# A gate computed with tanh in place of silu, and the clearing of the attention sum moved from VectorE to GpSimd

## The edit

The gate is written as z (1 + tanh z), where z is half of the mixed expert output: the routing weights are halved where they are made (the denominator is 2e + 2), and silu(2z) = z (1 + tanh z). ScalarE applies tanh, and VectorE gets one more instruction, (tanh z + 1) * z. The clearing of a slot of `acc` goes from VectorE to GpSimd, at the end of its list for the step; it waits for the product that reads the slot. The adding of the output projection waits on a new semaphore for it. GpSimd's first clearing is eight of 128x512 in place of one of 128x4096.

```diff
             dve.wait_ge(exp_ready, 1)
-            link(nc.vector.tensor_scalar(i1[:, :], m2[:, :], 1.0, None, ALU.add))
+            link(nc.vector.tensor_scalar(i1[:, :], m2[:, :], 2.0, 2.0, ALU.mult, ALU.add))
             link(nc.vector.reciprocal(wt[:, 0, :], i1[:, :]))
...
-            nc.gpsimd.memset(acc[:, :, :], 0.0).then_inc(acc_zero, 1)
+            for j in range(STEPS):
+                nc.gpsimd.memset(acc[:, j, :], 0.0).then_inc(acc_clear, 1)
...
+            def clear(c, i):
+                j = (i - LAG) % STEPS
+                pool.wait_ge(gated, 2 * c + 2)
+                close_wait(pool, passed)
+                nc.gpsimd.memset(acc[:, j, :], 0.0).then_inc(acc_clear, 1)
...
                     norm(it, i, 3)
+                if c is not None:
+                    clear(c, i)
...
-            def silu(c):
+            def tanh(c):
                 act.wait_ge(mixed, 2 * c + 2)
-                nc.scalar.activation(yg[0][:, :], yg[1][:, :], ACT.Silu).then_inc(silu_done, 1)
+                nc.scalar.activation(yg[0][:, :], yg[1][:, :], ACT.Tanh).then_inc(tanh_done, 1)
...
             def accumulate(it, i):
+                dve.wait_ge(acc_clear, (it // KV_HEADS) * STEPS + i + 1)
                 dve.wait_ge(wo_done, count(it, i) + 1)
...
             def gate(b, j):
                 c = b * STEPS + j
-                dve.wait_ge(silu_done, c + 1)
+                dve.wait_ge(tanh_done, c + 1)
+                nc.vector.scalar_tensor_tensor(out=yg[0][:, :], in0=yg[0][:, :], scalar=1.0, in1=yg[1][:, :],
+                                               op0=ALU.add, op1=ALU.mult).then_inc(gated, 1)
                 dve.wait_ge(acc_added, count(b * KV_HEADS + KV_HEADS - 1, j) + 1)
+                dve.wait_ge(gated, 2 * c + 1)
                 nc.vector.tensor_tensor(yg[0][:, :], yg[0][:, :], acc[:, j, :], ALU.mult).then_inc(gated, 1)
                 dve.wait_ge(xo_loaded, 16 * c + 16)
-                dve.wait_ge(gated, 2 * c + 1)
+                dve.wait_ge(gated, 2 * c + 2)
                 nc.vector.tensor_tensor(xo[:, :], xo[:, :], yg[0][:, :], ALU.add).then_inc(out_ready, 1)
-                nc.vector.memset(acc[:, j, :], 0.0).then_inc(gated, 1)
```

More of the change, by code:

```diff
@@ L1000, in stage_attention @@
             sem("a_ident_done"), sem("a_ident_split"), sem("a_mask_done"), sem("a_mask_split"))
-        tables_loaded, acc_zero = sem("a_tables_loaded"), sem("a_acc_zero")
+        tables_loaded, acc_clear = sem("a_tables_loaded"), sem("a_acc_clear")
         passed = sem("a_passed")
@@ L1016, in stage_attention @@
         idx_ready, gathered = sem("a_idx_ready"), sem("a_gathered")
-        xo_loaded, mixed, silu_done, gated, out_ready, out_stored = (
-            sem("a_xo_loaded"), sem("a_mixed"), sem("a_silu_done"), sem("a_gated"), sem("a_out_ready"),
+        xo_loaded, mixed, tanh_done, gated, out_ready, out_stored = (
+            sem("a_xo_loaded"), sem("a_mixed"), sem("a_tanh_done"), sem("a_gated"), sem("a_out_ready"),
             sem("a_out_stored"))
@@ L1460, in step @@
                 if c is not None:
-                    silu(c[0] * STEPS + c[1])
+                    tanh(c[0] * STEPS + c[1])
                 if nx:
@@ L1616, in _ @@
             dve.wait_ge(rot_loaded, 64)
-            dve.wait_ge(acc_zero, 1)
             rope_q(0, 0)
```

## The program it belongs to

```python
x = L0_attn_x
xn = _layernorm(x, axis=-1)
s = _L0_attn_ref(xn, Wq, Wk, Wv, Wo)                 # 16 heads, 4 KV heads, head size 128, causal softmax
g = _silu(_L0_ffn_ref(xn, gate_w, w1, w2, w3))       # 8 experts, the top 2 mixed by their routing weights
x = x + s * g
```

## Where the time went without the edit

| what | value |
|---|---|
| time, median of 3 runs (lowest to highest) | 4414.29 us (4411.07 to 4414.61) |
| the profiled execution: its own time, its span | 4416.85 us, 4414.6 us |
| busy: PE, VectorE, ScalarE, GpSimd | 95%, 55%, 43%, 22% |
| ScalarE table loads at L1433 (silu) in the attention | 29, 1.283 us each |
| ScalarE table loads at L1399 (exp) in the attention | 28, 35.9 us in all |
| silu, L1433 | 32, 0.632 us each |
| VectorE mix, L1554; product, L1562; sum, L1565; clearing, L1566 | 32 each; 0.752, 0.682, 0.692, 0.485 us |
| GpSimd clearing of all of `acc`, L1145 | once, 3.513 us for 128x4096 |

### Profiler output for the unedited kernel

The page is one execution under the profiler, slowest core; times in us unless marked ns, Lnnn a source line. Parts: engine busy times, 40 slices in busy tenths (PEclk is TensorE's granted clock), DMA queues, the critical chain, the costliest instruction groups (busy, mean ns, idle before and its releaser), DMA issues.

```text
span 4414.6 us, 65115 instructions
## 1 busy us (share of the span) xinstructions
PE 4177.6 (95%) x21938; PEld 3595.0 (81%) x21938; DVE 2431.9 (55%) x4344; ACT 1887.3 (43%) x3872; POOL 957.0 (22%) x1323
## 2 busy tenths in 40 slices
PE   4699999999999999999899998999989999899997
PEld 3588888888889999999788887888878888787885
DVE  6534434434344444444566666666666666666566
ACT  2333333333334434444344455444554444544444
POOL 6200000000000000000232343333433333323333
PEclk9799999999999999999999999999999999999999
DMA  6643333333334444444400022000130002200001
GB/s 238 218 140 114 115 113 114 113 115 114 110 103 157 136 144 140 152 143 141 123 25 10 24 65 89 11 24 24 55 99 11 24 14 64 83 27 25 15 21 66
DMA packets 302628, 388.22 MB, mean 88 GB/s; under 512 B 14096, under 2 KB 205584, under 8 KB 302480
## 3 DMA queue, kind: packets, MB, share of 16 engines
q1 hardware_dynamic: 282080, 331.02, 23.5%
q0 software_dynamic: 11520, 37.76, 2.9%
q10 hardware_dynamic: 8880, 17.56, 1.0%
HBM read 327.76 MB, written 58.53 MB: 88 GB/s over the span
## 4 chain that ended last, share of the span: by engine, by line
PE 41%; issue 4%; DVE 3%; ACT 2%; DMA 1%; POOL 0%; DVEq 0%; ACTq 0%; POOLq 0%; SPq 0%
PE a_ps L1276 9%; PE a_po L1302 8%; PE a_pm L1226 7%; PE a_pm L1319 6%; PE a_ppt L1290 5%; PE a_pm L1241 3%; PE a_ps L1241 1%; PE a_ppt L1252 1%; PE a_ps L1279 1%; DMA a_yg<-expert_out,a_idx 1%; ACT a_wh L1422 1%; DVE a_nmax L1505 1%; DVE a_wl L1541 0%; ACT a_prob L1399 0%; DVE a_ptl L1517 0%
## 5 line engine op out<-in xcount | busy, mean ns | idle before, releaser
L759 PE MATMUL e_up<-e_xth,e_up_hi 128*128 128x512 f32 (+1 forms) x2128 | 774.7, 364 | 3.5 <-DVE e_xtl L848 3.5
L759 PE MATMUL e_up<-e_xtl,e_up_hi 128*128 128x512 f32 (+1 forms) x2128 | 774.6, 364 | 0.0
L759 PE MATMUL e_up<-e_xth,e_up_lo 128*128 128x512 f32 (+1 forms) x2128 | 774.1, 364 | 0.0
L855 DVE TENSOR_TENSOR e_h<-e_up,e_gate 128x512 f32<-128x512 f32 (+1 forms) x266 | 167.1, 628 | 1085.8 <-ACT e_gate L807 1085.8
L807 ACT ACTIVATE e_gate<-e_up 128x512 f32<-128x512 f32 (+1 forms) x266 | 145.7, 548 | 1150.5 <-PE e_up L759 1150.5
L1154 POOL TENSOR_SCALAR a_prob<-a_prob,a_recip 128x896 f32<-128x896 f32 (+7 forms) x512 | 397.6, 789 | 971.9 <-DVE a_recip L1510 971.1
L1517 DVE TENSOR_TENSOR a_ptl<-a_ppt,a_pth 128x512 fp32r<-128x512 f32 x576 | 386.1, 686 | 329.4 <-ACT a_pth L1409 329.4
L1409 ACT ACTIVATE a_pth<-a_ppt 128x512 fp32r<-128x512 f32 x576 | 331.6, 597 | 528.8 <-PE a_ppt L1290 528.6
L1399 ACT ACTIVATE a_prob<-a_ps,a_nmax 128x896 f32<-128x896 f32 (+7 forms) x512 | 379.6, 743 | 295.5 <-DVE a_nmax L1505 295.3
L759 PEld LDWEIGHTS e_up<-e_xth,e_up_hi 128*128 128x128 f32 x2128 | 400.1, 188 | 53.1 <-issue 3.9
L759 PEld LDWEIGHTS e_up<-e_xth,e_up_lo 128*128 128x128 f32 x2128 | 400.0, 188 | 48.6
(11 more groups left out here) (244 smaller groups left out, 8519.8 us busy)
## 6 DMA issues: line engine op xcount, KB each, us to landing
e_raw<-in_L_ffn_w SPq DMA_DIRECT2D x405, 512.0 KB, 4.3
a_raw<-in_L_attn_Wq SPq DMA_DIRECT2D x16, 1024.0 KB, 5.1
a_raw<-in_L_attn_Wo SPq DMA_DIRECT2D x16, 1024.0 KB, 5.4
expert_out<-e_yo ACTq DMA_DIRECT2D x10, 1024.0 KB, 6.1
r_xin<-in_L_attn_x SPq DMA_DIRECT2D x8, 1024.0 KB, 7.6
xn_rows<-r_xn SPq DMA_DIRECT2D x8, 1024.0 KB, 5.3
xt_hi<-r_xth SPq DMA_DIRECT2D x8, 1024.0 KB, 13.1
xt_lo<-r_xtl SPq DMA_DIRECT2D x8, 1024.0 KB, 13.2
```

The source lines that it names most:

```text
L759: last = nc.tensor.matmul(p_up[m % 2][k][:, 0:n], ws[:, m % ROOM, k, d, :], xs[:, d, 0:n], start=(i == 0), stop=(i == 3 * DC - 1))
```

## On the chip

The kernel needs nearly the same time, 0.19% more.

| | median us | runs | lowest to highest |
|---|---|---|---|
| kernel before | 4414.50 | 20 | 4410.66 to 4416.87 |
| changed kernel | 4422.16 | 20 | 4418.19 to 4428.67 |

The ratio is 1.0019, with a 95% interval of 1.0013 to 1.0025: slower by 7.7 us, or 6 to 11 us by the interval. Changed and unchanged kernel were timed again on another chip: 4422.52 against 4413.05 us, 1.0021 [1.0012, 1.0030].

A forecast was written before the change was run, and what follows sets the result against it. In gated steps the chain from mix through silu, scores and VectorE's gate to the next probability remainders was taken to bound; 8 to 9 us off against some 14 added, net about +5, gave 4419 us, range 4404 to 4431.

The forecast's parts named there:

- the loads: ScalarE before silu: about 57 table loads of 1.28 us disappear, 73 us of ScalarE time, but only 8 to 9 us come off.
- the loads before exp: ScalarE's table loads ahead of exp end before the maximum does, in the steps read, and give nothing.
- the alternative that named 30 us of gain from both loads: Both loads worth nearly their length in long steps: gain about 30 us against 14, kernel 4398 us; faster overall given 0.19.
- VectorE's net cost in the long steps: VectorE's gate: 0.48 us clearing swapped for a 0.75 us instruction plus 0.1 us wait; 0.35 us more in about 20 steps, 7 us.
- the gates that wait for a gather: Short steps and tail, some 10 to 12: new instruction stands before the output tile, costing 0.8 us each, 8 to 9 us.
- GpSimd's clearing beside the last sum: GpSimd's clearing of one slot, about 0.44 us, fits beside VectorE's last sum.
- outside the 32 gated steps nothing changes that the end waits for: Whole kernel: only the 32 gated steps were taken to change anything the end waits for; no size given for the rest.

## Looking back

### Why the prediction was right on the whole, and where its terms were off

The forecast was 4419 us, with no change beyond 0.2% as the likeliest case; the kernel took 4422.16 us against 4414.50 us before, 0.19% slower, within the range of 4404 to 4431 us. The interval, 0.13 to 0.25%, reaches past that 0.2%, and part of the nearness is luck: three terms were off by 2 to 3 us each, and not all in one direction.

**The main cause of the loss is the added VectorE instruction, (tanh z + 1) * z, which runs in every gate ahead of the output tile and ahead of the next step's probability remainders.** With tanh and that instruction the kernel took 4430.98 us and with tanh alone 4410.52 us, both on one chip, 20.5 us apart for 32 gates. Taken out of the changed kernel, it left one that is 10.1 us faster than the kernel before (8 to 18 us by the interval). The two other parts give back about half of the 20.5 us: tanh alone gained 6.8 us, the clearing on GpSimd alone 5.8 us, both together 10.1 us.

**Right: the loads.** The prediction said that tanh shares the table set of exp, so that 57 loads of 1.28 us disappear and hardly count. They did disappear, 73.8 us of ScalarE's busy time, and tanh alone made the kernel 6.8 us faster (interval 2.6 to 10.6, where 8 to 9 were forecast). The Trainium skill lists exp and tanh in one set (ScalarE: Activation LUTs, section "Table sets: the hidden batching unit"); the trace agrees, with no load between exp and tanh in any gate. The reason for the small worth was right as well: the silu waited for the mix too. Over the 32 gates the activation starts after the mix by 11.2 us in sum before and 1.1 us after, so the loads held it up by 10.1 us in all: 0.77, 1.02, 0.26 and 0.47 us in four gates of a sequence and next to nothing in the rest (the prediction put the first two that it read at 0.95 and 0.25 us; for the first its own rows give 1.04). Not all of that arrives. With tanh alone the copy of the queries in the first gate waits 0.35 us for PE's transposes, and in the step of tile 6 (a step is one tile of queries) the chain of work that the end waits for moves from PE to VectorE's gate, which makes that step 0.34 us longer. In the third sequence the six steps that can be compared are 1.2 us shorter in sum, and 1.5 us with the 0.30 us of tile 5 from the first sequence: some 6 us for four sequences. The last gated step of a sequence, which got 0.2 to 1.0 us longer in three of the sequences, takes 1.7 us of that back. So the traces account for about 4 us, as an estimate, within the interval of the measured gain.

**Right, but for 0.4 us: the loads before exp.** They were said to end before VectorE's maximum does and to give nothing. In 23 of the 28 the load had ended 0.12 us or more before the maximum; in the other five it ended last, by 0.05 to 0.11 us. So the alternative that named 30 us of gain from both loads did not come.

**Mis-sized: VectorE's net cost in the long steps.** The forecast was +0.35 us each, from 0.75 us for the new instruction, 0.1 us for a wait, less 0.48 us for the clearing. Measured, the gate from its first instruction to the next remainder went from 1.93 to 2.13 us, +0.20 us, and the long steps are 0.2 to 0.3 us longer than with tanh alone. With the clearing left on VectorE that stretch is 2.59 us, so the new instruction costs 0.66 us there: it takes 0.68 us and not 0.75, the product starts 0.72 us behind its start, and the last sum then follows the product after 0.73 us in place of 0.79. The clearing's move takes 0.47 us off again (0.53 us where the new instruction is absent, 1.93 to 1.40 us).

**Right: the gates that wait for a gather.** The prediction said 0.8 us each, since the clearing stood behind the output tile and the new instruction stands ahead of it. From the first instruction of the gate to the last sum it is 0.74 us more. In the tail gather, mix, tanh and gate follow each other with nothing beside them, and there the time from the last projection sum to the last output sum, start to start, went from 11.97 to 13.56 us, 0.8 us for each of two gates. Before:

```profile
4399.48 0.68 DVE L1537 TENSOR_TENSOR a_acc<-a_acc,a_pm 128x512 f32<-128x512 f32 x1
...
4411.45 0.69 DVE L1565 TENSOR_TENSOR a_xo<-a_xo,a_yg 128x512 f32<-128x512 f32 x1
```

After:

```profile
4397.92 0.68 DVE L1549 TENSOR_TENSOR a_acc<-a_acc,a_pm 128x512 f32<-128x512 f32 x1
...
4411.48 0.69 DVE L1580 TENSOR_TENSOR a_xo<-a_xo,a_yg 128x512 f32<-128x512 f32 x1
```

**Right: GpSimd's clearing beside the last sum.** It takes 0.53 us (0.44 us was the estimate) and never holds up the gather: the copy of the gather's indices starts 0.20 or 0.27 us behind the last sum's end wherever it waits for it, before and after.

**Missed: GpSimd's closing drain.** The prediction said that outside the 32 gated steps nothing changes that the end waits for: it followed the clearing in each gate and not what it does behind the last one. In the kernel before, the last thing GpSimd does is to wait until the last gather has landed (4408.7 us), and its drain of 5.3 us ends at 4414.2 us, before SyncE has seen the output land. In the changed kernel the last clearing comes ahead of that drain, now 5.7 us, which starts at 4411.7 us, and the program ends at 4417.6 us where the output had landed at 4414.4. With that one clearing left out the wait at the end was 0.2 us and not 3.1, and the median 3.45 us lower (the intervals of the two overlap, the traces don't leave it open). Put together, as an estimate: 3 us for the drain and 2 us less from the loads, against 3 us less in some 20 long steps (20 x 0.15), take the forecast of +5 to +7 us, where +7.7 was measured.

### What to carry to other kernels

A removed ScalarE load, like any work that is partly hidden, is worth at most the time by which it ends after everything else that the next instruction waits for; 73 us of busy time came to 7. When work is traded between engines, ask which side of the handover it stands on: a new instruction ahead of the signal that starts the next gather made the output tile 0.74 us later here, more than its own 0.68 us, and the 0.5 us clearing behind it delayed that gather by nothing. And when an engine gets a new last instruction of the program, look at what closes behind it: here the last clearing, which nothing reads, set the end.

### What the runs showed of the hardware

- GpSimd's drain at the end of the block took 5.3 us behind the wait for a gather (four profiles) and 5.7 us behind a memset (the other four). VectorE's took 0.7 to 1.2 us, ScalarE's 0.66 us.
- A table load took 1.283 us and nothing more: exp's accumulator read ended at 2615.65 us, the load started at 2615.67, and silu at 2616.97. The Trainium skill (ScalarE: Activation LUTs, section "What ACT_TABLE_LOAD costs") adds a drain of about 1.38 us to each switch; this trace has no such gap, and the measurement decides here.
- Single steps without a gate, the same work in every round, took 1.5 us more now and then: the step of tile 5 that ends at 3104 us took 22.83 us in the profile before and 21.33 us after. The granted clock in the stretch from 3085 to 3105 us was 0.97 in the first and 1.00, the full 2.4 GHz, in the second. What makes it dip wasn't tried. Two such steps were in the profile of before and none in that of the changed kernel. They account for 3.0 of the 4.7 us by which those two spans (3.0 us apart) differ less than the medians (7.7 us).
